# Eleven normalisations move out of blocks of their own into the heads of the stages that read them

## The diff under test

`norm` becomes a class `Norm` whose steps are methods for one sequence, and a class `Head` that strings one or two of them together for each engine. A head is called at the beginning of each engine's function in the block of the stage that reads the norm, and that stage waits for the norm's output sequence by sequence (`head.wait`). `recycle` is called ahead of the layer norm, not behind it. `g1` and `g3` run in one head with the layer norm that they read, on other PSUM banks; `g4` and the gated MLP stand in the recurrence's block. RMS squares go to GpSimd (`g1`, `g3`, `g4`) or VectorE (`g2`) in place of ScalarE. The final norm `n3f` stays a block. In the routers the rounding of x waits for each sequence, two fills go ahead of the norm, and the weight splits go ahead of the split of x.

```diff
+class Norm:
+    def centre(self, pe, b):
+        if self.src_ready is not None:
+            pe.wait_ge(self.src_ready, b + 1)
+        self.nc.tensor.matmul(self.xc[b], self.core.center_w[:], self.src[:, cols(b)], start=True, stop=True).then_inc(self.centered, 1)
+
+    def square(self, engine, nc_engine, b):
+        if self.center:
+            engine.wait_ge(self.centered, b + 1)
+        elif self.src_ready is not None:
+            engine.wait_ge(self.src_ready, b + 1)
+        if b >= 2:
+            engine.wait_ge(self.var_ready, b - 1)
+        to = self.sq[:, b % 2, :]
+        if self.center:
+            self.nc.scalar.activation(to, self.xc[b], ACT.Square).then_inc(self.squared, 1)
+        else:
+            nc_engine.tensor_tensor(to, self.src[:, cols(b)], self.src[:, cols(b)], ALU.mult).then_inc(self.squared, 1)
...
+    def inverse(self, act, b):
+        act.wait_ge(self.var_ready, b + 1)
+        if b >= 2:
+            act.wait_ge(self.out_ready, b - 1)
+        self.nc.scalar.activation(self.rs[:, b % 2, :], self.var[b], ACT.Ln, bias=self.core.eps[:, self.eps_col:self.eps_col + 1]).then_inc(self.ln_ready, 1)
+        act.wait_ge(self.ln_ready, b + 1)
+        self.nc.scalar.activation(self.rs[:, b % 2, :], self.rs[:, b % 2, :], ACT.Exp, scale=-0.5).then_inc(self.rs_ready, 1)
...
+class Head:
+    def gpsimd(self, pool):
+        if self.second is not None:
+            for b in range(B):
+                self.second.square(pool, self.core.nc.gpsimd, b)
+
+    def tensor(self, pe):
+        first, second = self.first, self.second
+        for b in range(B + 2):
+            if first.center and b < B:
+                first.centre(pe, b)
+            if 1 <= b <= B:
+                first.variance(pe, b - 1)
+            if second is not None and b >= 3:
+                second.variance(pe, b - 3)
+            if b == B - 1:
+                self.ahead.tensor_early(pe)
+        if second is not None:
+            second.variance(pe, B - 1)
+        self.ahead.tensor(pe, self.last.out_ready)
+
+    def scalar(self, act):
+        self.core.nc.scalar.preload_act_table_set("natural_log_exp_and_others")
+        first = self.first
+        if first.center:
+            first.square(act, None, 0)
+        for b in range(B):
+            if first.center and b + 1 < B:
+                first.square(act, None, b + 1)
+            first.inverse(act, b)
+            if self.second is not None and b >= 2:
+                self.second.inverse(act, b - 2)
+        if self.second is not None:
+            self.second.inverse(act, B - 2)
+            self.second.inverse(act, B - 1)
+        self.ahead.scalar(act)
...
+def layer_norm(core, st, name, **places):
+    recycle(core)
+    return Norm(core, st, name, core.sum, core.x, center=True, eps_col=0, **places)
...
-        post_norm(core, "n0a", front)
-        router(core, "r0", "sigmoid_groups", front, top=4, gates_t=gt, ex=ex)
+        head = Head(core, layer_norm(core, st, "n0a"), ahead=front)
+        router(core, "r0", "sigmoid_groups", front, head, top=4, gates_t=gt, ex=ex)
...
                 def round_x(b):
+                    head.wait(act, b)
                     nc.scalar.activation(x_hi[:, cols(b)], x[:, cols(b)], ACT.Copy).then_inc(x_rounded, 1)
 
+                head.scalar(act)
                 round_x(0)
...
-            post_norm(core, "n2a", rope)
-            norm(core, "g1", core.x, xn, False, 0, core.gammas[:, 0, 0:1])
-            rope_attention(core, "h2", rope, x=xn, heads=2)
+            after_a2 = layer_norm(core, sh, "n2a", xc=(5, 3, 4, 7), var=(0, 1))
+            g1 = Norm(core, sh, "g1", core.x, xn, center=False, eps_col=0, gamma=core.gammas[:, 0, 0:1], src_ready=after_a2.out_ready, var=(5, 3, 4, 7))
+            rope_attention(core, "h2", rope, Head(core, after_a2, g1, rope), x=xn, heads=2)
...
-        post_norm(core, "n2f", front)
-        norm(core, "g3", core.x, xn, False, 2, core.gammas[:, 1, 0:1])
-        recurrence(core, front, xn, x2)
-        norm(core, "g4", x2, xn, False, 2, core.gammas[:, 1, 1:2])
-        gated_mlp(core, front, xn, x2)
+        after_e2 = layer_norm(core, st, "n2f", var=(0, 1))
+        g3 = Norm(core, st, "g3", core.x, xn, center=False, eps_col=2, gamma=core.gammas[:, 1, 0:1], src_ready=after_e2.out_ready, var=(4, 5, 6, 7))
+        recurrence(core, front, Head(core, after_e2, g3, front), xn, x2)
...
+                for b in range(B):
+                    g4.square(pool, nc.gpsimd, b)
...
+                out(0)
+                out(1)
+                g4.variance(pe, 0)
+                g4.variance(pe, 1)
+                out(2)
+                out(3)
+                g4.variance(pe, 2)
+                g4.variance(pe, 3)
+                grow(0)
                 for b in range(B):
-                    out(b)
+                    if b + 1 < B:
+                        grow(b + 1)
+                    shrink(b)
```

More of the change, by code:

```diff
@@ L194, in _, with __init__, wait, x_in @@
                 nc.vector.tensor_scalar(tables[:, 0:2, :], tables[:, 2:4, :], scale, None, ALU.mult)
-def norm(core, name, src, dst, center, eps_col, gamma=None, ahead=None):
-    nc = core.nc
-    ahead = ahead or Ahead()
-    with Stage(core, name) as st:
[L203 to L210, removed]
+class Norm:
+    def __init__(self, core, st, name, src, dst, *, center, eps_col, gamma=None, src_ready=None, xc=(4, 5, 6, 7), var=(2, 3)):
+        self.core, self.nc, self.src, self.dst, self.center, self.eps_col, self.gamma, self.src_ready = core, core.nc, src, dst, center, eps_col, gamma, src_ready
+        self.sq, self.rs = (st.sb(f"{name}_{n}", [P, 2, T]) for n in ("sq", "rs"))
+        self.centered, self.squared, self.var_ready, self.ln_ready, self.rs_ready, self.out_ready = (
+            st.sem(f"{name}_{n}") for n in ("centered", "squared", "var_ready", "ln_ready", "rs_ready", "out_ready"))
+        self.xc = [core.psum[:, k, :] for k in xc]
+        self.var = [core.psum[:, var[b % len(var)], :] for b in range(B)]
+        self.var_banks = len(var)
+    def wait(self, engine, b):
+        engine.wait_ge(self.out_ready, b + 1)
+    def x_in(self, b):
+        return self.xc[b] if self.center else self.src[:, cols(b)]
+    def centre(self, pe, b):
[14 more added lines that the diff above has]
+            nc_engine.tensor_tensor(to, self.src[:, cols(b)], self.src[:, cols(b)], ALU.mult).then_inc(self.squared, 1)
+    def variance(self, pe, b):
+        pe.wait_ge(self.squared, b + 1)
+        if b >= self.var_banks:
+            pe.wait_ge(self.ln_ready, b - self.var_banks + 1)
+        self.nc.tensor.matmul(self.var[b], self.core.mean_w[:], self.sq[:, b % 2, :], start=True, stop=True).then_inc(self.var_ready, 1)
+    def inverse(self, act, b):
[5 more added lines that the diff above has]
+        self.nc.scalar.activation(self.rs[:, b % 2, :], self.rs[:, b % 2, :], ACT.Exp, scale=-0.5).then_inc(self.rs_ready, 1)
+    def scale(self, dve, b):
+        dve.wait_ge(self.rs_ready, b + 1)
+        if self.gamma is None:
+            self.nc.vector.tensor_tensor(self.dst[:, cols(b)], self.x_in(b), self.rs[:, b % 2, :], ALU.mult).then_inc(self.out_ready, 1)
+        else:
+            self.nc.vector.scalar_tensor_tensor(self.dst[:, cols(b)], self.x_in(b), self.gamma, self.rs[:, b % 2, :], ALU.mult, ALU.mult).then_inc(self.out_ready, 1)
@@ new lines, with __init__, sync, vector @@
+class Head:
+    def __init__(self, core, first, second=None, ahead=None):
+        self.core, self.first, self.second, self.ahead = core, first, second, ahead or Ahead()
+        self.last = second or first
+        self.wait = self.last.wait
+    def sync(self, sp):
+        self.ahead.sync(sp)
+    def gpsimd(self, pool):
[31 more added lines that the diff above has]
+        self.ahead.scalar(act)
+    def vector(self, dve):
+        first, second, nc = self.first, self.second, self.core.nc
+        if not first.center:
+            first.square(dve, nc.vector, 0)
+        for b in range(B):
+            if not first.center and b + 1 < B:
+                first.square(dve, nc.vector, b + 1)
+            first.scale(dve, b)
+            if second is None:
+                self.ahead.vector(dve, b)
+            elif b >= 2:
+                second.scale(dve, b - 2)
+        if second is not None:
+            second.scale(dve, B - 2)
+            second.scale(dve, B - 1)
@@ L211, in _, with norm @@
+def norm(core, name, src, dst, ahead):
+    with Stage(core, name) as st:
+        head = Head(core, Norm(core, st, name, src, dst, center=True, eps_col=0), ahead=ahead)
+        with core.nc.Block() as block:
             @block.sync
             def _(sp):
-                ahead.sync(sp)
+                head.sync(sp)
             @block.tensor
             def _(pe):
-                def centre(b):
-                    if center and b < B:
-                        nc.tensor.matmul(xc[b], core.center_w[:], src[:, cols(b)], start=True, stop=True).then_inc(centered, 1)
```

(79 more changed lines are left out.)

125 lines of the change are left out of this document (46 added, 79 removed).

## What the kernel has to compute

```python
def _layernorm(x, axis=-1, eps=1e-05):
    m = jnp.mean(x, axis=axis, keepdims=True)
    v = jnp.var(x, axis=axis, keepdims=True)
    return (x - m) / jnp.sqrt(v + eps)
# after every part: x = _layernorm(x + part(x))
...
def _rmsnorm(x, gamma):            # L2 ffn: of x ahead of q, k, v, and of attn_out ahead of the experts
    rms = jnp.sqrt(jnp.mean(x * x, axis=-1, keepdims=True) + EPS)
    return x / rms * gamma
...
def _rmsnorm(x, gamma):            # L3 recurrence: of x ahead of W_in, and of x2 ahead of W_grow
    n = jnp.sqrt(jnp.sum(x * x, axis=-1, keepdims=True))
    return gamma * jnp.sqrt(jnp.float32(x.shape[-1])) * (x / n)
```

## Baseline

| what | value |
|---|---|
| median of 3 runs | 1871.43 us (1869.72 to 1880.97) |
| the profiled execution | 1872.35 us, span 1870.5 us |
| granted TensorE clock, mean | 0.918 |
| PE busy | 1559.7 us (83%) |
| DVE busy | 1026.5 us (55%) |
| ACT busy | 1019.9 us (55%) |
| POOL busy | 750.2 us (40%) |

### One profiled run, no edit

How to read it: one execution, slowest core, us unless ns; L and a number is a source line. 1 busy time by engine, 2 the same in 40 slices (tenths; PEclk the granted TensorE clock), 3 DMA queues, 4 the chain that set the end, 5 groups by cost and what they waited for, 6 DMA issues and landing times. The chain is left out here.

```text
span 1870.5 us, 27202 instructions
## 1 busy us (share of the span) xinstructions
PE 1559.7 (83%) x8756; PEld 999.1 (53%) x8756; DVE 1026.5 (55%) x2122; ACT 1019.9 (55%) x2186; POOL 750.2 (40%) x700
## 2 busy tenths in 40 slices
PE   5658977860976899999689999999889998758898
PEld 3336733330974566666355555555448885323685
DVE  5955766630224555555255555555458885642575
ACT  4324554550424455555556556556548887654686
POOL 1223530127343566665165555555324441000463
PEclk8968988985887899999889999999989999979899
DMA  1007311021223222222211111111036551000331
GB/s 40 1 14 155 79 52 58 1 94 46 77 71 101 45 57 60 65 57 46 70 44 46 36 45 43 38 46 40 18 118 246 211 221 51 1 0 20 113 112 41
DMA packets 62166, 125.50 MB, mean 67 GB/s; under 512 B 14354, under 2 KB 29571, under 8 KB 55532
## 3 DMA queue, kind: packets, MB, share of 16 engines
q1 hardware_dynamic: 59724, 119.57, 21.9%
q0 software_dynamic: 2304, 4.24, 0.7%
HBM read 79.39 MB, written 11.35 MB: 49 GB/s over the span
## 5 line engine op out<-in xcount | busy, mean ns | idle before, releaser
L1750 ACT ACTIVATE h_probs<-psum,h_nmax 128x512 f32<-128x512 f32 (+3 forms) x256 | 132.6, 523 | 132.9 <-DVE h_nmax L1828 78.4
L1828 DVE TENSOR_REDUCE h_nmax<-psum 128x1 f32<-128x512 f32 (+3 forms) x256 | 113.6, 486 | 119.0 <-PE psum L1639 119.0
L1565 POOL TENSOR_TENSOR h_swapped<-h_swapped,rope_tables 128x512 f32<-128x512 f32 x64 | 81.6, 1275 | 184.0 <-DMA h_swapped<-h_raw 184.0
L818 ACT ACTIVATE psum<-psum,f_b 128x512 f32<-128x512 f32 x200 | 132.3, 662 | 25.6 <-PE psum L778 25.6
L1750 ACT ACTIVATE a_probs<-psum,a_nmax 128x512 f32<-128x512 f32 (+3 forms) x128 | 67.5, 527 | 125.2 <-DVE a_nmax L1828 76.9
L1565 POOL TENSOR_TENSOR a_swapped<-a_swapped,a2f_a_tables 128x512 f32<-128x512 f32 x64 | 82.6, 1290 | 126.1 <-DMA a_swapped<-a_raw 126.0
L744 POOL TENSOR_TENSOR e_lo<-e_gated,e_hi 128x512 fp32r<-128x512 f32 x59 | 76.0, 1288 | 140.9 <-ACT e_hi L830 140.9
L853 DVE TENSOR_TENSOR e_lo<-psum,e_hi 128x512 fp32r<-128x512 f32 x168 | 114.7, 683 | 25.4 <-ACT psum L818 25.3
L1636 PE MATMUL psum<-h_k,h_q 64*128 64x384 f32 (+3 forms) x512 | 104.9, 485 | 22.0 <-DVE h_p_t L1837 16.8
L776 PE MATMUL psum<-f_x_hi,f_w_hi 128*128 128x512 f32 x272 | 108.0, 397 | 6.0 <-DVE e_gated L867 4.1
L1646 PE MATMUL psum<-ident,h_probs 128*128 128x128 f32 x640 | 109.1, 278 | 0.4 <-ACT h_probs L1750 0.4
(11 more groups left out here) (460 smaller groups left out, 4069.0 us busy)
## 6 DMA issues: line engine op xcount, KB each, us to landing
e_gate<-gates SPq DMA_DIRECT2D x39, 1024.0 KB, 4.7
a_swapped<-a_raw SPq DMA_DIRECT2D x128, 128.0 KB, 2.3
h_swapped<-h_raw SPq DMA_DIRECT2D x256, 64.0 KB, 2.0
e_gate<-gates SPq DMA_DIRECT2D x16, 512.0 KB, 8.4
f_w<-in_l_experts SPq DMA_DIRECT2D x17, 256.0 KB, 5.2
f_w<-in_l_experts SPq DMA_DIRECT2D x32, 128.0 KB, 4.7
slots<-a_empty SPq DMA_DIRECT2D x1, 2600.0 KB, 7.6
e_got<-slots SPq DMA_DIRECT2D x8, 325.0 KB, 5.3
```

What stands on the lines that cost most here:

```text
L818: nc.scalar.activation(to, hidden_bank(n), ex.act_func, **bias(n)).then_inc(act_ready, 1)
L1565: nc.gpsimd.tensor_tensor(swapped[:, j, :], swapped[:, j, :], tables[:, 2 * j + 1, :], ALU.mult).then_inc(sin_ready, 1)
L1750: nc.scalar.activation(probs[:, j % 4, 0:(q + 1) * P], ring[j % RING][:, 0:(q + 1) * P], ACT.Exp, bias=nmax[:, j % 8:j % 8 + 1], accum_out ...
L1828: nc.vector.tensor_reduce(nmax[:, j % 8:j % 8 + 1], ring[j % RING][:, 0:(q + 1) * P], AX.X, ALU.max, negate=True).then_inc(max_ready, 1)
```

## On the chip

Run time went down by 1.3%.

| kernel | median | runs | ratio to the kernel before, 95% interval |
|---|---|---|---|
| before, same chip | 1873.43 us | 4 | 1 |
| changed | 1852.99 us (1846.22 to 1855.84) | 4 | 0.9869 (0.9841 to 0.9897) |

What follows compares the result with a forecast made beforehand. Between large stages, a TensorE, ScalarE and VectorE chain over four sequences and the meeting behind it were taken as the bound. Gains of 8.5 + 8 + 7.5 + 12 = 36 us gave 1836 us, 1825 to 1850 in 8 of 10 cases.

Steps and rivals of the forecast that it cites:

- 8.5 us for n2a with g1: Between the last x and the attention's first rounding, 13.9 us shrink to some 4.5, less 1 us for recycle.
- 8 us for n2f with g3: The layer norm n2f followed by g3 has the same form as n2a and g1: 8 us more gained.
- 7.5 us at the recurrence's end: From the last add to the gated MLP, 11.6 us shrink to about 4, with half of g4 done earlier.
- a shorter rest than it assumed: Last sequence's second norm at n2a and g1: square 1.3 us, matmul about 1, Ln, Exp and multiply about 2; some 4.5.
- 2 us each, 12 in all: At six single junctions most of ScalarE's 4.23 us idle and a table load go, less a microsecond for the moved recycle.
- The microsecond for the moved recycle: Ahead of the layer norms, the meeting with recycle takes 1.27 us against 0.29 without, so 1 us comes back.
- the chains behind the routers keep their length: The gates' chains behind the routers, and the experts themselves, keep their length; no gain counted there.
- the way to a slower kernel: In-order lists keep heads from ending earlier, seven recycles show at 1 us each, twelve GpSimd squares add 8: 1886 us.

## Looking back

### Why the prediction was too high: 36 us forecast, 24.5 us measured

The direction was right: 36 us, or 1.9%, were forecast and 24.5 us (1.3%) came. The median of the four runs, 1852.99 us, lies 3 us above the range of 1825 to 1850; the ratio 0.9869 on the 1871.43 us that the prediction started from gives 1846.9 us, inside it. That the sum came this close is in part luck: 5.3 us of gains that it did not have (3.1 in router 0, 2.2 in the gated MLP) met a loss of 4.3 us that it did not have either (the clock in the direction attention).

Some words for what follows. A norm is named by its place: n0a and n0f are the layer norms behind the attention and the feed-forward part of layer 0, and so on; g1 to g4 are the RMS norms. The recycle clears semaphores between two meetings of all engines. A junction runs from the last write of the residual sum to the first work of the stage that reads the norm. "Low" is time at TensorE's lower granted level, 1.2 GHz and not 2.4. Eight kernels were traced: the one before, the one after, and six variants of the change.

**The main cause of the gain is that the merged norms overlap and lose the meetings between them, and this held.** The prediction said that between two norms in a row only the last sequence's second norm would be left, 8.5 us for n2a with g1 and 8 us for n2f with g3, and 7.5 us at the recurrence's end. The traces have 8.1, 6.3 and 7.4 us, and 2.2 us more inside the gated MLP. With only these merges in place the kernel took 1852.8 us against 1874.0 before (ratio 0.9887), level with the full change.

How much of this is overlap can be read for n2a with g1, between the last x and the attention's first rounding: 13.9 us before, 3.6 us after. Before, 4.1 of the 13.9 were two meetings (1.27 and 0.29 us) and two table loads (1.28 us each), all gone from there, and 9.8 were g1's own work, of which 3.6 are left. So 6.2 us are overlap and 4.1 us meetings and table loads; no run took these apart. On the other side n2a itself, from the last sum to the last x, rose from 10.2 to 12.4 us with no low clock in either: 1.0 us is the recycle, the other 1.2 us is not in the prediction, and comes with running a second norm in the same lists (with the pairs alone n2f rose from 10.2 to 12.2 us, 0.9 of it the recycle). The prediction's 8.5 us was nearly met because this loss and a shorter rest than it assumed (3.6, not 4.5 us) cancel.

**The step that failed is "2 us each, 12 in all" for the six single junctions.** They gave 4.2, 0.6, -0.9, 1.1, -0.8 and 1.2 us in the trace (n0a, n0f, n1a, n1f, g2, n3a), 5.4 in all. With only these six norms moved the kernel took 1871.6 us, 0.1% under the one before (interval 0.3% under to 0.1% over). The prediction counted some 3 us gained at each hand-over, from the norm's last output to the reader's first work, and 1 us lost to the moved recycle. The first was nearly so, the second was not. (The norm's own time runs here from the last sum to its last output, so a recycle ahead of it is in it.)

| norm | hand-over, before | after | last sum to last output, before (low) | after (low) | after, recycle left out (low) |
|---|---|---|---|---|---|
| n0a | 7.0 | 2.7 | 13.0 (6.3) | 13.1 (5.9) | 11.4 (3.2) |
| n0f | 3.1 | 1.6 | 12.0 (3.4) | 13.0 (3.4) | 12.5 (3.4) |
| n1a | 3.7 | 2.6 | 12.0 (4.3) | 13.9 (7.4) | it was kept |
| n1f | 2.8 | -0.8 | 10.2 (0.0) | 12.7 (3.4) | 10.2 (0.0) |
| g2 | 4.0 | 2.4 | 12.2 (3.4) | 14.7 (10.2) | stays ahead in all |
| n3a | 4.1 | 0.6 | 10.5 (0.0) | 12.8 (3.4) | 10.2 (0.0) |

The hand-overs gave 15.6 us, 2.6 each. But the norms themselves took 10.3 us more, where the sum had 6 (1 us for the recycle at each of the six, though at g2 none moved). The five moved recycles are 4.6 of these. The rest is the clock and g2. At n1f and n3a the norm met 3.4 us at the lower clock after the change and none before; with the recycle left out both took 10.2 us with none. Of the five kernels with the recycle ahead of n1f four had low clock there, three of the five at n3a, and of the three kernels without it none at either. What each costs can be read at n1f: with four extra matmuls added further ahead it had the recycle and no low clock, and took 11.2 us, 1.0 more than before; the full change's 12.7 us has 1.5 more with its 3.4 us at 1.2 GHz. So the longer meeting costs its own microsecond, and at these two norms TensorE's clock often came on top. That the meeting brings the low clock is not shown: at n2a it was the other way round, with none in the full change and 3.4 us with the recycle left out.

**At g2 no recycle moved, and the norm still took 2.5 us more.** A recycle stands ahead of it in both kernels. Its squares moved from ScalarE to VectorE, which also has the router's two fills ahead of them; they run beside GpSimd's weight splits, which the change lets start during the norm; and TensorE's averages met 10.2 us of low clock, where the kernel before had 3.4. The third square and the average behind it in the kernel before, and the third square in the one after with the GpSimd work beside it:

```profile
...
1362.38 0.61 ACT L238 ACTIVATE g_sq<-sum_fm 128x512 f32<-128x512 f32 x1
...
1363.04 1.13 PE L227 MATMUL psum<-g_sq,mean_w 128*128 128x512 f32 x2 [0.48 <-ACT g_sq L238]
...
```

```profile
...
1349.93 0.88 DVE L235 TENSOR_TENSOR f_g_sq<-sum_fm 128x512 f32<-128x512 f32 x1
...
1350.35 1.05 POOL L698 TENSOR_TENSOR f_w_lo<-f_w,f_w_hi 128x256 fp32r<-128x256 f32 x1
...
```

With GpSimd's old order alone put back, no split runs beside the norm, and the low clock in it is 10.2 us again:

```profile
...
1356.61 0.69 DVE L235 TENSOR_TENSOR f_g_sq<-sum_fm 128x512 f32<-128x512 f32 x1
...
1357.35 3.78 PE L241 MATMUL psum<-f_g_sq,mean_w 128*128 128x512 f32 x4 [1.12 <-DVE f_g_sq L235]
...
```

The square takes 0.69 us there, not 0.88, but the norm still took 14.4 us against 14.7. So the splits beside it cost 0.3 us and not the bulk. What is left in that trace: the third square starts 7.7 us after the last sum, where it was 6.5, since VectorE's list has it behind the first output, and one average takes 1.9 us at the low clock, where it was 1.1. These 1.2 and 0.8 us cover most of the rest; no run takes them apart.

**The microsecond for the moved recycle held.** TensorE's idle time ahead of the norms' first matmul rose by 0.7 to 1.3 us at all seven layer norms. With the recycle left out at six of them (all but n1a) the kernel took 1844.7 us, against 1853.0 with them (ratios 0.983 and 0.9869, with intervals that overlap), and the six idle times went back to 1.03 to 1.12 us, 6.1 us less in all.

**What the sum did not have at all is TensorE's clock.** Layer 1's direction attention, whose code is untouched, took 108.4 us instead of 104.2: it spent 23.1 us and not 8.6 at 1.2 GHz. VectorE, ScalarE and GpSimd were busy in it for the same time, so the clock is the cause there: 4.3 us for 14.5 us of low clock.

Over the whole kernel it is an estimate. Over the 52 runs of all eight kernels that have a clock on record, taken within each kernel, one us more at the lower level goes with 0.28 us more span (correlation 0.81). The mean low time was 316 us before (20 runs, from 294 to 342) and 326 us after (4 runs): about 3 us given back, which the spread of the kernel before could hide. With the pairs alone it was 302 us, with the single norms alone 338 us. The mean spans were 1872.9, 1849.8, 1851.1 and 1869.4 us in this order; brought to the same low time at 0.28 the changed kernel gains 26 us, the pairs alone 18 and the single norms alone 10. A correlation does not show which way cause runs, since a longer idle stretch also lowers the clock.

The Trainium skill, in "TensorE: Matmul & The Clock Gate", section "Part 1: The HAM clock gate", says that the activity window runs freely, so that the same kernel can meet it at another phase from run to run. The runs agree: the one kernel before had 294 to 342 us of low clock in its 20 runs. The Trainium skill's rule for the loss, in the section "Terms" of the same page, is half of the throttled time; by it an estimate for those 10 us is 5 us. The runs have 0.28 us for each us, less than half, and that decides here.

**A gain that the prediction did not see is router 0's chain.** From its scores to the first expert it fell from 23.0 to 19.9 us, because the change lets GpSimd split the weights during the norm and no longer beside VectorE's small operations. With the old order alone put back it was 23.2 us. The prediction held that the chains behind the routers keep their length.

**Of the way to a slower kernel half came.** The prediction gave 1886 us for the case that the heads end no earlier, seven moved recycles show at 1 us each and twelve squares on GpSimd add 8 us. The recycles did show, at 7.0 us in all. But the heads did end earlier, and the squares did not add 8 us: in g1 they took 1.04 us each, the first ones beside ScalarE's work on the layer norm, and only the last stood in the 3.6 us between the two norms' ends.

What stays open is what decides when the clock comes back in a stretch of steady matmuls. From TensorE's first matmul behind its 1.82 us pause at the attention's start, the clock took 3.9 to 4.4 us to rise in four kernels (before, the pairs alone, n0f alone put back, the recycles left out) and 18.2 to 19.4 us in the other four, at the same work. After the change, and then with n0f alone put back (the second stretch of each begins at the rise):

```profile
core 0: us, PE busy (x) PEld busy (x) DVE busy (x) ACT busy (x) POOL busy (x), PEclk, DMA share, GB/s
281.45:299.70 18.25, 17.44 (x119) 7.52 (x121) 8.21 (x18) 7.20 (x11) 0.00 (x0) 0.50 0.00 1
299.80:310.00 10.20, 7.73 (x91) 4.24 (x89) 7.39 (x17) 4.86 (x9) 1.26 (x1) 1.00 0.01 2
```

```profile
core 0: us, PE busy (x) PEld busy (x) DVE busy (x) ACT busy (x) POOL busy (x), PEclk, DMA share, GB/s
282.32:286.70 4.38, 4.38 (x29) 1.71 (x29) 0.47 (x1) 1.51 (x2) 0.00 (x0) 0.50 0.00 0
286.80:300.00 13.20, 10.18 (x114) 5.21 (x119) 10.17 (x26) 6.86 (x12) 0.00 (x0) 1.00 0.00 1
```

Four extra matmuls in the idle stretch ahead held the clock up for 7 us but did not bring it back sooner (111.0 us for the attention). With n0f alone put back the attention was fast (103.8 us), but so it was with n0f merged and the recycles gone (104.3 us), and neither placement can be called the cause. In the first of these the 4.6 us came back as a loss of 3.8 us at g2, and the whole stayed at 1852.8 us.

### What to carry to other kernels

Merging a block pays where its work can overlap sequence by sequence with what stands ahead of it, as two norms in a row do (6 to 8 us each here); where only a hand-over goes, what it gives (2.6 us here) is soon spent by what is moved ahead of the work. A meeting that moves from behind a chain to ahead of it costs its length and may cost TensorE's clock at the chain's start, so measure the chain again and not only the gap. An idle GpSimd during a norm is a good place for work that would otherwise run beside VectorE's small operations (3.1 us in router 0, for 0.3 us at g2), and leaving out the clearing of semaphores is worth trying where there are enough of them.

### What the runs showed of the hardware

- VectorE's 128x64 tensor_tensor with both inputs in SBUF took 0.22 to 0.25 us with GpSimd idle and 1.02 to 1.06 us when it met a GpSimd operation over SBUF (0.99 to 1.08 us long). The Trainium skill, "SBUF — State Buffer", section "Who interferes with whom", says that such a VectorE instruction contends with a GpSimd one that reads SBUF; the trace agrees, with 0.25 against 1.06 us for the same line.
- One stage of unchanged code took 103.8 to 111.0 us in the eight kernels, with 8.2 to 28.3 us of it at the lower granted clock and the other engines' busy time unchanged. The junction at g2 took 20.6 to 20.8 us in the three kernels with the largest share (14.2 to 17.0 us), where the full change had 17.0 us with 11.7.
- In that stage the clock rose 3.9 to 4.4 us after steady matmuls began in four of the kernels and 18.2 to 19.4 us after in the other four.
- A meeting of all engines between two blocks cost TensorE 1.03 to 1.12 us of idle time, and one with a clearing of semaphores 1.72 to 2.42 us. Ahead of the same norm (n1a) it was 1.90 us, and 2.30 us with the two clearings before it left out.
